# The scan of the tensor product in four parts over eight components, with its flags in the PSUM bank of the frame

## The chip, the cores and the metric

The kernel is one program on one NeuronCore of a Trainium2 chip. The core has five engines with queues of their own: TensorE (matmuls), VectorE, ScalarE, GpSimd and SyncE (it issues DMAs); they wait for each other by semaphores. The metric is the time of one execution on the device in microseconds (us), as the median of several runs.

## The reference

Two layers of a graph network on 12,500 nodes with 32 features and 400,000 edges, which come sorted by their target `dst`. The first layer is attention over each node's edges. The second, where the change lies, is an equivariant tensor product: each edge has a radial weight `R` (a network of 64 hidden units on the edge's weight) and a direction `Y`; the features of the source node are multiplied with both, and the messages are summed over the edges of each target.

```python
def layer(x, f):
    return x + f(maximum(layernorm(x), 0))

# layer 1: attention
scores = einsum('ehd,ehd->eh', q[dst], k[src]) / sqrt(8)
e = exp(scores - segment_max(scores, dst)[dst])
out = segment_sum(e * v[src], dst) / segment_sum(e, dst) @ Wo

# layer 2: tensor product; 8 scalars and 8 vectors a node = 32 components
R = relu(abs_distances[:, None] @ w1 + b1) @ w2 + b2       # [E, 384]
Y = spherical_harmonics(rel_vec)
Fj = features[src]
for each pair of orders (lo, li) and each lf:
    msg[lo] += norm * einsum('euv,ef,evi,ofi->euo', R, Y[lf], Fj[li], C[lo, lf, li])
out = zeros.at[dst].add(msg)
```

## The kernel before

The sorted edges are cut into 128 rows, one a partition, of 3132 slots. A chunk is 54 slots of every partition, 6912 edges; there are 58 chunks. The program has five parts, one after the other: a prologue (layer norm and tables), attention over the chunks, the nodes' attention result, the tensor product over the chunks, and the nodes' sums. In both edge parts GpSimd gathers the source rows of a chunk by 54 indirect DMAs, one a slot. The sum over a target's edges is a scan along the slots: `run = same * run + seed`, where the flag `same` is 1 if an edge has the target of the edge before it. The attention part makes these flags and keeps them for all slots in `same_all`.

In the tensor product (`tensor_product`) a chunk has 9 steps (`s`, 0 to 8) of 6 slots:

- TensorE: `radial` (L930, L931) gives the radial weights of 3 slots by 6 matmuls into PSUM `psR`, two groups a step; `sums` (L941, L944) adds up the products by matmuls with the identity into `psS`. Its last matmuls (L944) wait for the fold of the step. In its program step `s` is two radial groups for step `s+1`, then the sums of `s`; each radial group waits for the half of the products two groups before it, which frees its half of `psR`.
- VectorE: `products` (L1203, two halves), then pieces of other work, then `fold` (L1212). The pieces are set by two tables, `before` and `ahead`: in steps 1 to 4 the chunk before is finished (turned out of the edge's frame with the axes, L1221; seeds, L1232; in step 4 the scan, L1240), in steps 5 to 8 the next chunk is prepared (turned into the frame, L1178, and L1173).
- ScalarE: `red` (L1043) reads the sums of each step out of PSUM and so frees `psS`; `hidden` (L979, L982) in steps 0, 3 and 6; `show_axes` (L987) copies the 9 numbers of each edge's frame into the bank `psF`, in step 0 for finishing the chunk before and in step 4 for preparing the next; `flags` (L1014) spreads the 54 flags over the 32 components in SBUF tile `same_c4`; `store` (L1020) writes the scanned sums out; in step 0 the list of sources for the chunk after next is loaded (L1046), which GpSimd's gather (L915) waits for.

A scan runs over 55 columns a component: column 0 holds the running value of the chunk before in `seed` and a 0 in the flags, so all components lie in one flat line. Before, one scan takes 16 components, 880 elements. `seed`, `run` and the flags have the same shape. VectorE's and ScalarE's instructions run in the order of the program; nothing plans them anew.

Of the kernel before, what the change touches and what calls it, by code (L numbers as in the profile page):

```python
# [35 lines left out]
P = 128  # L36
# [360 lines left out]
def attention(nc, a, k):  # L397

    with ExitStack() as ctx:
# [40 lines left out]
        with nc.Block() as block:  # L440
# [84 lines left out]
            def _(vec):  # L525
# [14 lines left out]
                with vec.Fori(0, PAIRS) as i:  # L540
                    step = chain(vec, vec_done, base + i * (2 * steps))
                    for b in range(2):
# [13 lines left out]
                        step(v.tensor_copy(k["same"][:, bass.ds(at, T)], same[:, 1:T1]))  # L556
# [223 lines left out]
def tensor_product(nc, a, k):  # L780
# [11 lines left out]
    with ExitStack() as ctx:  # L792
# [24 lines left out]
        seed, same_c, run = sb("seed", [P, D, T1]), sb("same_c4", [P, D, T1]), k["run"]  # L817
# [7 lines left out]
        psF = pb("psF", [P, 512])  # L825
        axes = psF[:, 0:9 * T].rearrange("p (t n i) -> p t n i", n=3, i=3)
# [15 lines left out]
        with nc.Block() as block:  # L842
# [126 lines left out]
            def _(act):  # L969
# [35 lines left out]
                def seed_scalars(b, c):  # L1005

                    act.wait_ge(sum_free, c * SPC + SPC + 2)
                    act.wait_ge(scanned, c * 2 + 1)
                    nc.scalar.activation(seed[:, 0:VU, 1:T1], red[b][:, :, 0:VU].rearrange("p t u -> p u t"), ACT.Copy).then_inc(seeded, 1)

                def flags(c, at):

                    act.wait_ge(scanned, c * 2 + 1)
                    nc.scalar.activation(same_c[:, :, 1:T1], spread_front(k["same"][:, bass.ds(at, T)], D), ACT.Copy).then_inc(flags_ready, 1)  # L1014

                def store(c, at):

                    act.wait_ge(scanned, c * 2 + 3)
# [15 lines left out]
                def body(i, first, last):  # L1034
                    for b in range(2):
# [3 lines left out]
                        for s in range(SPC):  # L1039
                            if s == 0:  # L1040
                                act.wait_ge(red_free, c + 1)
                            act.wait_ge(sum_ready, c * SPC + s + 1)
# [7 lines left out]
                            if s == 4 and more:  # L1050
                                act.wait_ge(frame_here[1 - b], (c + b) * 8 + 16)
                                show_axes(1 - b, c * 2 + 1, False)
                            if s == 5 and not (first and b == 0):
                                store(c - 1, at - T)
                            if s == 5:
                                flags(c, at)
# [8 lines left out]
                seed_scalars(1, CHUNKS - 1)  # L1065
                store(CHUNKS - 1, SLOTS - T)
# [3 lines left out]
            def _(vec):  # L1070
# [11 lines left out]
                step(v.memset(same_c[:, :, 0:1], 0.0))  # L1082
# [131 lines left out]
                def finish(step, b, c, n, copies):  # L1214
# [14 lines left out]
                    elif n == 4:  # L1229
                        vec.wait_ge(scanned, c * 2 + 1)  # L1230
# [3 lines left out]
                    else:  # L1234
                        if n == 5:
# [3 lines left out]
                        lo = (n - 5) * (D // 2)  # L1239
                        v.tensor_tensor_scan(flat(run, lo, lo + D // 2), flat(same_c, lo, lo + D // 2),  # L1240
                                             flat(seed, lo, lo + D // 2), 0.0, ALU.mult, ALU.add).then_inc(scanned, 1)
# [110 lines left out]
def gnn_kernel(nc, a):  # L1352
    with ExitStack() as ctx:
# [11 lines left out]
        k["same"] = sb("same_all", [P, SLOTS])  # L1365
# [46 lines left out]
```

## Time and profile before

| | us |
|---|---|
| median of 3 runs | 12407.65 (12392.9 to 12410.75) |
| the profiled execution | 12396.98 |
| its span, first to last instruction | 12395.1 |
| GpSimd busy | 6675.9 (54%) |
| VectorE busy | 5081.9 (41%) |
| TensorE matmuls busy | 4041.2 (33%) |
| ScalarE busy | 2017.9 (16%) |

No engine is busy throughout, so the shares don't tell the bound; the slices of the span show GpSimd at 7 tenths in the attention part and at 3 to 5 in the tensor product, which lies from about 5068 us to 12236 us. There the page shows for each engine a stretch in each chunk without work. The chain that ended last reaches back only through the last hundred microseconds, the nodes' sums. So the stage is read from its waits, its stretches and its timelines.

### The profile page before, as it was taken

The numbers are of one execution on the slowest core, as the hardware profiler recorded it, in microseconds if no ns is written. First come the engines' busy times: TensorE is split into PE (matmuls) and PEld (weight loads), VectorE is DVE, ScalarE is ACT, GpSimd is POOL, SyncE is SP. The second block draws the span as 40 slices with busy tenths as digits, with TensorE's granted clock in tenths as the row PEclk, the third lists the DMA queues.
The fourth block names the chain that finished last, engine by engine and source line by source line (L and its number), as shares of the span: only waits on it lengthen the run. The fifth ranks groups of instructions, "written<-read, shape, count | busy, mean of one in ns | idle before, by whom it ended". The sixth has DMA issues, their size and how long they took to land. (4 is left out here: it accounts for less than half of the span.)

```text
span 12395.1 us, 70608 instructions
## 1 busy us (share of the span) xinstructions
PE 4041.2 (33%) x20406; PEld 3051.2 (25%) x20406; DVE 5081.9 (41%) x4758; ACT 2017.9 (16%) x2056; POOL 6675.9 (54%) x6677
## 2 busy tenths in 40 slices
PE   1000000000000000364645555554646455555544
PEld 0000000000000000243434344343434343443433
DVE  2233333333333332354545445454545454544544
ACT  0111112111111110011111111111111111111111
POOL 6777777777777775534343434434343434343343
PEclk5555555555555555677777777777777777777777
DMA  5111112111111111122222212121212122221211
GB/s 212 51 54 54 54 54 61 54 54 55 54 54 54 54 57 39 39 56 48 55 49 55 49 50 54 48 56 44 60 44 57 47 55 50 55 49 48 56 47 44
DMA packets 416998, 691.52 MB, mean 56 GB/s; under 512 B 170350, under 2 KB 247902, under 8 KB 405070
## 3 DMA queue, kind: packets, MB, share of 16 engines
q1 hardware_dynamic: 174376, 356.79, 11.0%
q0 software_dynamic: 213216, 166.16, 6.5%
q10 hardware_dynamic: 29382, 168.33, 3.3%
q14 instruction: 19, 0.16, 0.0%
q8 instruction: 5, 0.08, 0.0%
HBM read 345.81 MB, written 190.98 MB: 43 GB/s over the span
## 5 line engine op out<-in xcount | busy, mean ns | idle before, releaser
L915 POOL DMA_INDIRECT feat<-scratch_h,src x3132 | 2979.2, 951 | 4211.2 <-DMA src<-in_src 3274.0
L483 POOL DMA_INDIRECT kv<-scratch_kv,src_i x3132 | 3292.3, 1051 | 1079.2 <-issue 1065.5
L1203 DVE TENSOR_TENSOR prod<-psR,ops 128x1536 f32<-128x1536 f32 x1044 | 1790.6, 1753 | 3379.5 <-remote 2334.9
L941 PE MATMUL psS<-prod,ident 128*128 128x192 f32 x11136 | 2031.4, 342 | 2497.1 <-ACT red L1043 2420.7
L941 PEld LDWEIGHTS psS<-prod,ident 128*128 128x128 f32 x11136 | 1959.0, 201 | 2660.4 <-issue 2597.2
L700 PE MATMUL psA<-ident,tail 128*36 128x128 f32 x3 | 0.8, 413 | 4540.5 <-DVEq L725 4540.5
L930 PE MATMUL psR<-whigh,stack 128*128 128x512 f16 x3132 | 1239.7, 396 | 437.0 <-issue 385.4
L931 PE MATMUL psR<-wlow,capped 128*128 128x512 f16 x3132 | 1244.0, 397 | 317.5 <-issue 315.9
L1043 ACT ACTIVATE red<-psS,scales 128x192 f32<-128x192 f32 x522 | 219.4, 420 | 5899.2 <-remote 3925.3
L700 PEld LDWEIGHTS psA<-ident,tail 128*36 128x36 f32 x3 | 0.3, 127 | 4541.2 <-DVEq L725 4541.1
L589 DVE TENSOR_TENSOR qk<-psQ,kv 128x1728 f32<-128x1728 f32 x58 | 113.6, 1958 | 1387.8 <-DMA kv<-scratch_kv,src_i 1387.8
L509 ACT ACTIVATE psD<-decay 128x1980 f32<-128x1980 f32 x58 | 107.4, 1851 | 3035.8 <-issue 2991.8
L944 PE MATMUL psS<-prod,ident 128*128 128x192 f32 x2784 | 553.8, 327 | 56.0 <-issue 55.6
L930 PEld LDWEIGHTS psR<-whigh,stack 128*128 128x128 f16 x3132 | 307.5, 98 | 825.8 <-issue 454.0
L931 PEld LDWEIGHTS psR<-wlow,capped 128*128 128x128 f16 x3132 | 308.1, 98 | 734.8 <-issue 437.6
L944 PEld LDWEIGHTS psS<-prod,ident 128*128 128x128 f32 x2784 | 468.8, 190 | 54.4 <-issue 53.1
L1212 DVE TENSOR_TENSOR prod<-prod 128x576 f32<-128x576 f32 x522 | 357.9, 686 | 2.2
L1221 DVE TENSOR_TENSOR parts<-red,psF 128x1296 f32<-128x1296 f32 x174 | 256.0, 1499 | 194.1 <-ACT psF L987 194.1
L585 DVE TENSOR_TENSOR_SCAN psQ<-psQ,qseed 128x1760 f32<-128x1760 f32 x58 | 222.2, 3831 | 246.6 <-issue 246.4
L1178 DVE TENSOR_TENSOR parts<-feat,psF 128x1296 f32<-128x1296 f32 x174 | 256.0, 1500 | 137.6 <-ACT psF L987 137.4
L516 ACT ACTIVATE out<-sums 128x1944 f32<-128x1944 f32 x58 | 220.2, 3796 | 458.7 <-issue 435.2
L1173 DVE TENSOR_REDUCE ops<-parts 128x432 f32<-128x1296 f32 x174 | 279.0, 1633 | 0.3 <-issue 0.3
(253 smaller groups left out, 3992.7 us busy)
## 6 DMA issues: line engine op xcount, KB each, us to landing
units<-in_wT SPq DMA_DIRECT2D x348, 288.0 KB
scratch_state<-out ACTq DMA_DIRECT2D x58, 1080.0 KB
scratch_qexp<-zeros ACTq DMA_DIRECT2D x32, 1566.0 KB
kv<-scratch_kv,src_i POOLq DMA_INDIRECT x3132
qin<-scratch_qexp SPq DMA_DIRECT2D x58, 864.0 KB
feat<-scratch_h,src POOLq DMA_INDIRECT x3132
stack<-high SPq DMA_DIRECT2D x348, 144.0 KB
stack<-low SPq DMA_DIRECT2D x348, 144.0 KB
```

Source lines behind the costliest of these rows:

```text
L483: nc.gpsimd.indirect_dma_start(kv[b][:, t, :], None, a["kv"], bass.IndirectOffsetOnAxis(ap=src_i[b][:, t:t + 1].bitcast(U32), axis=0)).the ...
L585: step(v.tensor_tensor_scan(flat(qrun), flat(qrun), flat(qseed), 0.0, ALU.mult, ALU.add))
L915: nc.gpsimd.indirect_dma_start(feat[b][:, t, :], None, a["h2"], bass.IndirectOffsetOnAxis(ap=src_i[b][:, t:t + 1].bitcast(U32), axis=0)).t ...
L930: nc.tensor.matmul(psR[:, g % 2, t, :], stack[:, slot, at:at + P], whigh[:, :], start=True, stop=False)
L931: last_mm = nc.tensor.matmul(psR[:, g % 2, t, :], capped[:, slot, at:at + P], wlow[:, :], start=False, stop=True)
L941: nc.tensor.matmul(psS[:, 0:GC].rearrange("p (x u) -> p x u", u=VU), ident[:, :], prod[r][:, :, j, :], start=(n == 0), stop=False)
L944: last_mm = nc.tensor.matmul(psS[:, 0:GC].rearrange("p (x u) -> p x u", u=VU), ident[:, :], prod[r][:, :, j, :], start=False, stop=(j == F ...
L1173: return v.tensor_reduce(ops[b][:, :, n + 1, VU:JC], parts[:, :, n, :].rearrange("p t (i u) -> p t u i", i=3), axis=AX.X, op=ALU.add)
L1178: step(v.tensor_tensor(parts[:, :, n, :].rearrange("p t (i u) -> p t i u", i=3), feat[b][:, :, VU:D].rearrange("p t (i u) -> p t i u", i=3 ...
L1203: v.tensor_tensor(prod[r][:, half * TRI * KINDS:(half + 1) * TRI * KINDS, :, :], psR[:, g % 2, :, :].rearrange("p t (x j u) -> p (t x) j u ...
L1212: v.tensor_tensor(prod[r][:, :, 0:FOLDS[s], :], prod[r][:, :, 0:FOLDS[s], :], prod[r][:, :, JC // 2:JC // 2 + FOLDS[s], :], ALU.add).then_ ...
L1221: step(v.tensor_tensor(parts[:, :, n, :].rearrange("p t (o u) -> p t o u", o=3), red[b][:, :, (n + 1) * VU:(n + 2) * VU].rearrange("p t (o ...
```

## The change

The flags of a chunk are spread over 8 components in place of 32 and lie in `psF`, the PSUM bank that holds the axes: 8 x 55 = 440 of its 512 numbers, where the axes take 486. The scan becomes four scans of 8 components, which all read these flags. Since axes and flags share the bank, they take turns on ScalarE: the flags of a chunk are written in step 4 of the next chunk, ahead of the `red` of that step, after VectorE has read the axes (`axes_read`); the axes for the next chunk then follow ahead of the `red` of step 5, after the four scans (`scanned`). Before, the flags were written in step 5 of their own chunk into a tile of SBUF. The attention part now keeps 55 flags a chunk, with the 0 of column 0, so that no memset is needed. The semaphore `scanned` counts four scans a chunk.

```diff
@@ attention
-                        step(v.tensor_copy(k["same"][:, bass.ds(at, T)], same[:, 1:T1]))
+                        step(v.tensor_copy(k["same"][:, bass.ds(i * 2 + b, 1), :].rearrange("p c t -> p (c t)"), same[:, :]))
@@ tensor_product
-        seed, same_c, run = sb("seed", [P, D, T1]), sb("same_c4", [P, D, T1]), k["run"]
+        seed, run = sb("seed", [P, D, T1]), k["run"]
...
+        same_c = psF[:, 0:VU * T1].rearrange("p (c t) -> p c t", t=T1)
         axes = psF[:, 0:9 * T].rearrange("p (t n i) -> p t n i", n=3, i=3)
@@ ScalarE
-                def flags(c, at):
-
-                    act.wait_ge(scanned, c * 2 + 1)
-                    nc.scalar.activation(same_c[:, :, 1:T1], spread_front(k["same"][:, bass.ds(at, T)], D), ACT.Copy).then_inc(flags_ready, 1)
+                def flags(c, reads):
+
+                    act.wait_ge(axes_read, reads)
+                    nc.scalar.activation(same_c, spread_front(k["same"][:, bass.ds(c, 1), :].rearrange("p c t -> p (c t)"), VU), ACT.Copy).then_inc(flags_ready, 1)
...
+                            if s == 4 and not (first and b == 0):
+                                flags(c - 1, c * 2 + 1)
+                            if s == 5 and more:
+                                act.wait_ge(scanned, c * KINDS + 1)
+                                act.wait_ge(frame_here[1 - b], (c + b) * 8 + 16)
+                                show_axes(1 - b, c * 2 + 1, False)
                             act.wait_ge(sum_ready, c * SPC + s + 1)
...
-                            if s == 4 and more:
-                                act.wait_ge(frame_here[1 - b], (c + b) * 8 + 16)
-                                show_axes(1 - b, c * 2 + 1, False)
                             if s == 5 and not (first and b == 0):
                                 store(c - 1, at - T)
-                            if s == 5:
-                                flags(c, at)
...
                 seed_scalars(1, CHUNKS - 1)
+                flags(CHUNKS - 1, CHUNKS * 2)
@@ VectorE
-                step(v.memset(same_c[:, :, 0:1], 0.0))
...
-                        lo = (n - 5) * (D // 2)
-                        v.tensor_tensor_scan(flat(run, lo, lo + D // 2), flat(same_c, lo, lo + D // 2),
-                                             flat(seed, lo, lo + D // 2), 0.0, ALU.mult, ALU.add).then_inc(scanned, 1)
+                        for kind in range((n - 5) * 2, (n - 5) * 2 + 2):
+                            lo = kind * VU
+                            v.tensor_tensor_scan(flat(run, lo, lo + VU), flat(same_c, 0, VU),
+                                                 flat(seed, lo, lo + VU), 0.0, ALU.mult, ALU.add).then_inc(scanned, 1)
...
-        k["same"] = sb("same_all", [P, SLOTS])
+        k["same"] = sb("same_all", [P, CHUNKS, T + 1])
```

ScalarE's program before, in the second chunk, from `hidden` of step 3 to `scalars` of step 5 (`red<-psS` is the `red` of a step, `psF<-frame` the axes, `out<-run` the store; in brackets the semaphores that an instruction waits for):

```order
L979 ACTIVATE units<-units,b,w 128x1152 [waits w_here1]
L982 ACTIVATE high<-units 128x1152 [waits stacked1,units_ready]
L1043 ACTIVATE red<-psS,scales 128x192 [waits sum_ready]
L987 ACTIVATE psF<-frame 128x486 [waits axes_read,frame_here0]
L1043 ACTIVATE red<-psS,scales 128x192 [waits sum_ready]
L1020 ACTIVATE out<-run 128x1728 [waits stored4,scanned]
L1022 DMA scratch_state<-out 128x1728 [waits run_copied]
L1014 ACTIVATE same_c<-same_all 128x32x54 [waits scanned]
L996 ACTIVATE ops<-feat 128x54x2x8 [waits ops_free,feat_here0]
```

The same place of ScalarE's program now (lines are 7 further on from the old ones at `red`):

```order
L980 ACTIVATE units<-units,b,w 128x1152 [waits w_here1]
L983 ACTIVATE high<-units 128x1152 [waits stacked1,units_ready]
L1015 ACTIVATE psF<-same_all 128x440 [waits axes_read]
L1050 ACTIVATE red<-psS,scales 128x192 [waits sum_ready]
L988 ACTIVATE psF<-frame 128x486 [waits axes_read,frame_here0,scanned]
L1050 ACTIVATE red<-psS,scales 128x192 [waits sum_ready]
L1021 ACTIVATE out<-run 128x1728 [waits stored4,scanned]
L1023 DMA scratch_state<-out 128x1728 [waits run_copied]
L997 ACTIVATE ops<-feat 128x54x2x8 [waits ops_free,feat_here0]
```

The flags moved from behind the store of step 5 to between `hidden` of step 3 and the `red` of step 4; the axes stay between the `red` of step 4 and that of step 5, and wait for the scans too.

VectorE's program before, in the second chunk, step 4 and the start of step 5 (`prod<-psR,ops` are the products, `prod<-prod` the fold, `run<-` the scan, `parts<-feat,psF` the first of the components):

```order
L1203 TENSOR_TENSOR prod<-psR,ops 128x1536 [waits radial_ready]
L1240 SCALAR_TENSOR_TENSOR run<-same_c,seed 128x880 [waits flags_ready4,run_copied,seeded,vec_done4]
L1240 SCALAR_TENSOR_TENSOR run<-same_c,seed 128x880 [waits vec_done4]
L1212 TENSOR_TENSOR prod<-prod 128x24x16 [waits prod_done]
L1203 TENSOR_TENSOR prod<-psR,ops 128x1536 [waits radial_ready,sum_free]
L1203 TENSOR_TENSOR prod<-psR,ops 128x1536 [waits radial_ready]
L1178 TENSOR_TENSOR parts<-feat,psF 128x54x24 [waits axes_ready,feat_here0]
```

The same place of VectorE's program now:

```order
L1205 TENSOR_TENSOR prod<-psR,ops 128x1536 [waits radial_ready]
L1243 SCALAR_TENSOR_TENSOR run<-psF,seed 128x440 [waits flags_ready4,run_copied,seeded,vec_done4]
L1243 SCALAR_TENSOR_TENSOR run<-psF,seed 128x440
L1243 SCALAR_TENSOR_TENSOR run<-psF,seed 128x440 [waits vec_done4]
L1243 SCALAR_TENSOR_TENSOR run<-psF,seed 128x440
L1214 TENSOR_TENSOR prod<-prod 128x24x16 [waits prod_done]
L1205 TENSOR_TENSOR prod<-psR,ops 128x1536 [waits radial_ready,sum_free]
L1205 TENSOR_TENSOR prod<-psR,ops 128x1536 [waits radial_ready]
L1180 TENSOR_TENSOR parts<-feat,psF 128x54x24 [waits axes_ready,feat_here0]
```

Nothing moved on VectorE; two scans became four, which read the bank `psF`. The wait for `flags_ready4` stood there before too, for flags that were written a chunk earlier.

## Rows read from the trace of the kernel before

**Rows 1.** Waits, 5571 to 11992 us: total, times, longest, in us.
```profile
ACT red L1043 <- remote: 3574.0, 77, 71.2
POOL feat L915 <- DMA src<-in_src: 2982.0, 51, 61.1
...
DVE prod L1203 <- remote: 2071.8, 124, 56.8
...
DVE parts L1178 <- ACT psF L987: 121.6, 44, 3.3
```

**Rows 2.** Timeline of GpSimd: start, duration in us, instruction, idle time before it.
```profile
8090.19 0.94 POOL L915 DMA_INDIRECT feat<-scratch_h,src  x1 [59.56 <-DMA src<-in_src]
...
8156.62 0.94 POOL L915 DMA_INDIRECT feat<-scratch_h,src  x1 [0.30 <-issue]
...
8216.08 0.94 POOL L915 DMA_INDIRECT feat<-scratch_h,src  x1 [58.53 <-DMA src<-in_src]
```

**Rows 3.** Stretches: length, busy us of PE, PEld, DVE, ACT, POOL, clock, DMA, GB/s.
```profile
8096.00:8165.00 69.00, 11.20 (x44) 5.72 (x41) 11.45 (x8) 0.68 (x2) 46.62 (x50) 0.56 0.11 22
8172.00:8213.30 41.30, 41.30 (x232) 33.09 (x231) 36.49 (x27) 14.78 (x17) 0.00 (x0) 1.00 0.34 93
```

**Rows 4.** Timeline of ScalarE, chunk 24.
```profile
8087.44 0.42 ACT L1043 ACTIVATE red<-psS,scales 128x192 f32<-128x192 f32 x1 [6.40 <-PE psS L944]
...
8164.66 0.42 ACT L1043 ACTIVATE red<-psS,scales 128x192 f32<-128x192 f32 x1 [68.32 <-remote]
...
8171.78 0.42 ACT L1043 ACTIVATE red<-psS,scales 128x192 f32<-128x192 f32 x1 [6.70 <-PE psS L944]
...
8173.55 1.16 ACT L982 ACTIVATE high<-units 128x1152 f16<-128x1152 f32 x1
...
8179.24 0.57 ACT L987 ACTIVATE psF<-frame 128x486 f32<-128x486 f32 x1
...
8213.32 0.42 ACT L1043 ACTIVATE red<-psS,scales 128x192 f32<-128x192 f32 x1 [6.39 <-PE psS L944]
```

**Rows 5.** Timeline of VectorE, chunk 24, steps 4 and 5.
```profile
8169.45 3.87 DVE L1240 TENSOR_TENSOR_SCAN run<-same_c,seed 128x880 f32<-128x880 f32 x2
8173.23 0.53 DVE L1212 TENSOR_TENSOR prod<-prod 128x384 f32<-128x384 f32 x1
8173.68 3.42 DVE L1203 TENSOR_TENSOR prod<-psR,ops 128x1536 f32<-128x1536 f32 x2
8179.84 1.50 DVE L1178 TENSOR_TENSOR parts<-feat,psF 128x1296 f32<-128x1296 f32 x1 [2.74 <-ACT psF L987]
```

**Rows 6.** Groups of instructions: busy us, mean ns of one, idle before.
```profile
L1240 DVE TENSOR_TENSOR_SCAN run<-same_c,seed 128x880 f32<-128x880 f32 x116 | 224.1, 1975 | 0.0
...
L585 DVE TENSOR_TENSOR_SCAN psQ<-psQ,qseed 128x1760 f32<-128x1760 f32 x58 | 222.2, 3831 | 246.6 <-issue 246.4 <-DVE frame_out L580 0.2
...
L595 DVE TENSOR_TENSOR_SCAN peak<-pen_c,score 128x220 f32<-128x220 f32 x58 | 35.8, 617 | 7.3
...
L1014 ACT ACTIVATE same_c<-same_all 128x1728 f32 x54 | 88.9, 1646 | 35.0 <-ACT out L1020 35.0
...
L987 ACT ACTIVATE psF<-frame 128x486 f32<-128x486 f32 x115 | 66.2, 575 | 10.4 <-issue 10.4
```

**Rows 7.** Timeline of TensorE, chunk 24, steps 3 to 5.
```profile
8165.21 5.56 PE L941 MATMUL psS<-prod,ident 128*128 128x192 f32 x20 [47.58 <-ACT red L1043]
...
8178.07 0.81 PE L944 MATMUL psS<-prod,ident 128*128 128x192 f32 x4
...
8178.72 0.38 PE L930 MATMUL psR<-whigh,stack 128*128 128x512 f16 x1
...
8181.31 3.41 PE L941 MATMUL psS<-prod,ident 128*128 128x192 f32 x20
```

**Rows 8.** A stretch of another chunk, columns as in rows 3.
```profile
5953.00:5964.00 11.00, 4.81 (x26) 4.33 (x27) 3.31 (x3) 0.42 (x1) 8.26 (x10) 1.00 0.23 51
```

More of the change, by code:

```diff
@@ L1007, in seed_scalars @@
                     act.wait_ge(sum_free, c * SPC + SPC + 2)
-                    act.wait_ge(scanned, c * 2 + 1)
+                    act.wait_ge(scanned, c * KINDS + 1)
                     nc.scalar.activation(seed[:, 0:VU, 1:T1], red[b][:, :, 0:VU].rearrange("p t u -> p u t"), ACT.Copy).then_inc(seeded, 1)
-                def flags(c, at):
-                    act.wait_ge(scanned, c * 2 + 1)
-                    nc.scalar.activation(same_c[:, :, 1:T1], spread_front(k["same"][:, bass.ds(at, T)], D), ACT.Copy).then_inc(flags_ready, 1)
+                def flags(c, reads):
+                    act.wait_ge(axes_read, reads)
+                    nc.scalar.activation(same_c, spread_front(k["same"][:, bass.ds(c, 1), :].rearrange("p c t -> p (c t)"), VU), ACT.Copy).then_inc(flags_ready, 1)
                 def store(c, at):
-                    act.wait_ge(scanned, c * 2 + 3)
+                    act.wait_ge(scanned, c * KINDS + KINDS + 1)
                     act.wait_ge(stored, c * 16 + 16)
@@ L1041, in body @@
                                 act.wait_ge(red_free, c + 1)
+                            if s == 4 and not (first and b == 0):
+                                flags(c - 1, c * 2 + 1)
+                            if s == 5 and more:
+                                act.wait_ge(scanned, c * KINDS + 1)
+                                act.wait_ge(frame_here[1 - b], (c + b) * 8 + 16)
+                                show_axes(1 - b, c * 2 + 1, False)
                             act.wait_ge(sum_ready, c * SPC + s + 1)
@@ L1229, in finish @@
                     elif n == 4:
-                        vec.wait_ge(scanned, c * 2 + 1)
+                        vec.wait_ge(scanned, c * KINDS + 1)
                         step(v.tensor_copy(seed[:, :, 0], run[:, :, T]), hold=False)
```

## Prediction

> **What bounds the kernel now.** Three views were read in this order: the waits of the tensor product, then a table of stretches of one chunk, then the timelines of ScalarE, VectorE, TensorE and GpSimd through that chunk. The reader is to see from the first that the engines take turns. In a window of 6421 us GpSimd waits 51 times for the list of sources, 2982.0 us in all [rows 1]: so 51 chunks stand there, a chunk takes 6421 / 51 = 125.9 us, and GpSimd is idle for 2982.0 / 51 = 58.5 us of it, before its gather. In the same window ScalarE's `red` waits 3574.0 us and VectorE's `prod` 2071.8 us, each about once a chunk for something up to 71.2 and 56.8 us long [rows 1].
>
> The timelines tell what alternates. The chunk numbered 24 is followed throughout (from its `red` of step 0 at 8087.44 to the next at 8213.32 [rows 4] it takes 125.88 us, the mean). Its gather of 54 rows starts at 8090.19, its last starts at 8156.62, and the next gather starts at 8216.08, after 58.53 us of waiting for the list [rows 2]. While it runs the others come almost to rest: from 8096 to 8165 TensorE is busy 11.20 us of 69, VectorE 11.45, ScalarE 0.68 [rows 3]. The `red` of step 2 ends the rest at 8164.66, 7.1 us after the last gather's end at 8157.56 [rows 2, 4]. Why they rest I cannot read; the rows show only that they do, in every chunk. From there the chunk runs to the next `red` of step 0 at 8213.32 [rows 4], which lets ScalarE load the next list, and 2.76 us later the next gather starts [rows 2]. The gather is 67.4 us, the return 7.1, the run of steps 2 to 0 48.7, the list 2.8: 125.9 together. These follow one another, so what lengthens the run of 48.7 us lengthens the chunk by as much. In it TensorE is busy 41.30 us of 41.30 from step 3 on [rows 3]: it never waits, and every wait put into it there is paid in full.
>
> **The change part by part.** *Flags on ScalarE.* Before, the flags of a chunk were spread in step 5 of that same chunk, a whole chunk before their scan; the scan follows VectorE's products at 8169.45 with no idle time [rows 5]. Now the flags go into the bank of the axes, in step 4 of the next chunk, between `hidden` of step 3 and the `red` of step 4, and the scan in the same step 4 waits for them. On ScalarE the `red` of step 3 starts at 8171.78 and the last instruction of `hidden` runs 8173.55 to 8174.71 [rows 4]. So the flags cannot start until 5.2 us after VectorE wants them. Their copy has 440 elements: from 575 ns for 486 elements and 1646 for 1728 [rows 6] an element costs 0.862 ns, so 440 take 575 - 46 x 0.862 = 535 ns. Bounds are 440/486 of 575, 0.52 us, and 0.575. With 0.04 us for the step from one instruction to the next they end at 8175.28, and VectorE's wait, which is new, ends at 8175.3: 5.85 us. Queued behind it on VectorE are the fold of step 4, the products of step 5 and the components; TensorE waits for fold and products.
>
> *Four scans in place of two.* A scan of 880 elements takes 1975 ns, one of 1760 that reads and writes PSUM 3831 [rows 6]; the line through both gives 2.11 ns an element and 119 ns fixed, so 1.047 us for 440. That PSUM flags cost no more per element is read from the second row. Two in a row take 3.87 us where their sum is 3.95, so 0.08 us overlap each time [rows 5, 6]; four take 4 x 1.047 - 3 x 0.08 = 3.95 us. Lower bound: half a scan each, 4 x 0.987 - 0.24 = 3.71. Upper: the 617 ns that another scan takes for 220 elements [rows 6], doubled, 4 x 1.234 - 0.24 = 4.70. I take 3.95, from the two rows with this operation's size.
>
> *The sum on VectorE.* The scans run 8175.3 to 8179.25. The old offsets are kept: the fold starts 0.09 before the scans end, the products 0.45 after the fold's start, and they take 3.42 [rows 5]. So fold 8179.16, products 8179.61 to 8183.03, components at 8183.0. Before, the components started at 8179.84, after 2.74 us in which VectorE waited for the axes [rows 5]. That idle time is the cover, 2.4 us in the mean (121.6 / 51) [rows 1]; it is used up, and 8183.0 - 8179.84 = 3.1 to 3.2 us are left. The axes themselves come in time: the fold ends at 8179.69, the last four sum matmuls take 0.81 [rows 7], so the `red` of step 4, 0.42 long, ends by 8181.0 and the axes, 0.57 long, by 8181.6 [rows 4].
>
> *The sum on TensorE.* The two radial groups of step 5 took 8178.72 to 8181.31, 1.30 each [rows 7]. Each needs one half of the products: the first starts at 8181.4, the second at 8183.05 and ends at 8184.35. The sums of step 5 so start at 8184.35 where they started at 8181.31 [rows 7]: 3.04 late. The two engines agree, and behind this point TensorE has no idle time to give back.
>
> *What costs nothing.* The flags' old copy, 1.65 us [rows 6], leaves step 5 of ScalarE; TensorE did not wait there, so nothing is gained, 0 to 1.1 us a chunk as bounds (1.646 - 0.535). The copy of 55 flags for 54 in the attention stage, and a memset less, are below 0.1 us a chunk, and lie in a stage that waits for its own gather. No list, gather or stack transfer is moved.
>
> *Sum.* In chunks 1 to 55, 3.1 us each: 170.5. The last two chunks have no gather beside them; I charge them half a chunk's loss between them, 1.5, an estimate. 12,396.98 + 172 = 12,569 for the profiled execution; the median of the runs shown lies 10.7 above it, so the forecast is 12,580. With the bounds a chunk loses 2.85 (3.71 for the scans) to 3.9 (4.70), and 1.75 if all of ScalarE's 1.1 were given back too: 12,505 to 12,624.
>
> TensorE will now stand still three times within 5 us: about 1.6 us before the last sums of step 4, 0.9 before the first radial group and 0.4 before the second. The nearest row is milder than feared: from 5953 to 5964 TensorE was busy 4.81 us of 11, and the granted clock there is 1.00, the 2.4 GHz level [rows 8]. The Trainium skill, "TensorE: Matmul & The Clock Gate", section "A second HAM failure mode: psum-queue depth-cycling", tells of the opposite: small idle times between groups of matmuls let the clock swing between half and full. By that rule the time would be that of the first rival; by the row it stays at the forecast, and the row decides here.
>
> **The rivals.** *The clock falls as well.* The same wait, but its idle times bring the 1.2 GHz level back in each chunk. For it: after each rest the first 20 sum matmuls, largely at that level, take 5.56 us, and 3.41 at the full one [rows 7]. Against it: the stretch from 5953, idle for more than half of its time at 1.00 [rows 8]. Price: 2.15 us for the sums of step 5, up to 2.6 more for two radial groups at half speed; 3.4 a chunk in the middle, 55 x 3.4 = 187, so 12,767. A few such chunks, say one in eight, add 23 and lie in the forecast's range.
>
> *The wait is hidden.* If the end of the rest or the start of the next gather hung on something that does not follow the `red` of step 0, the 3.1 us would vanish in it: 12,408. For it: over half of the period is not TensorE's or VectorE's work. Against it: the list's wait ends each time 2.8 us after that `red` [rows 2, 4].
>
> *Faster.* If ScalarE sets the pace in step 5, the shorter copy gives back 1.1 us a chunk, 61 in all: 12,347. It decides only if the flags are ready before VectorE ends its products of step 4, at 8169.5; as ScalarE's order stands, the `red` at 8171.78 and 2.9 us of `hidden` come first [rows 4]. And TensorE's 41.30 of 41.30 [rows 3] leave no wait that ScalarE causes.
>
> **How the numbers follow.** The forecast has a chance of 0.81, the clock in each chunk 0.08, hidden 0.06, faster 0.05. A difference below 0.2% (25 us) can't be told from none. Slower takes the first two and gets 0.89, same 0.06, faster 0.05. The range for 8 in 10 is 12,535 to 12,665: below, half a chunk's gain on ScalarE; above, the upper bound of the scans with some chunks at the lower clock.
>
> **What would show it.** In the profile after: 4 scans a chunk near 1.05 us; the first waits for ScalarE's `psF` about 5.8 us in each chunk; VectorE's components no longer wait for the axes; TensorE gets about 3 us of idle time in steps 4 and 5, and the run from `red` 2 to `red` 0 grows from 48.7 to about 51.8, with the gather's 67.4 and the return as they are. If the scan starts without idle time, the forecast is wrong at its first step; if it waits and the period stays at 125.9, at the step that lets nothing be given back; if the granted clock falls within the run, the first rival holds.

## The result and the profile after

The changed kernel takes 12,574.31 us (median of 6 runs, 12,559.14 to 12,589.29), the kernel before 12,400.28 in the 6 runs beside them: a ratio of 1.014, 95% interval 1.0127 to 1.0153. It is slower by 174 us, within the range, 6 us from the forecast. The profiled execution took 12,580.57 us; its span is 12,577.4, where that of before was 12,395.1.

The groups of instructions show the new forms (busy us in all, mean ns of one, idle time just before them and what ended it). The scan's and the flags' answer to [rows 6], the components' to the last of [rows 1].

```profile
L1243 DVE TENSOR_TENSOR_SCAN run<-psF,seed 128x440 f32<-128x440 f32 x232 | 230.1, 1054 | 317.6 <-ACT psF L1015 317.5
...
L1015 ACT ACTIVATE psF<-same_all 128x440 f32 x54 | 28.6, 529 | 0.0
...
L1180 DVE TENSOR_TENSOR parts<-feat,psF 128x1296 f32<-128x1296 f32 x174 | 255.9, 1501 | 4.9 <-ACT psF L988 4.9
```

The scan had no idle time before; now it has 317.6 us, ended by the flags' copy. The components' wait for the axes has all but gone. The waits of the window 5574 to 12168 us, which holds 51 chunks again, say how often (total, times, longest in us; they answer to [rows 1]):

```profile
ACT red L1050 <- remote: 3610.7, 84, 69.7
POOL feat L916 <- DMA src<-in_src: 3150.8, 51, 64.3
...
DVE run L1243 <- ACT psF L1015: 293.5, 51, 7.7
...
PE psS L945 <- DVE prod L1214: 79.1, 51, 1.6
```

The new wait comes in each of the 51 chunks, 293.5 / 51 = 5.75 us. TensorE waits for VectorE's fold in each too, which it did not before. GpSimd waits 61.8 us a chunk for its list where it waited 58.5: that is the longer run, seen from the engine that starts the next gather.

One chunk, numbered 25, in three timelines (start, duration in us, engine, line; in brackets the idle time before and what ended it). First VectorE, to be laid beside [rows 5]:

```profile
8379.66 3.97 DVE L1243 TENSOR_TENSOR_SCAN run<-psF,seed 128x440 f32<-128x440 f32 x4 [6.65 <-ACT psF L1015]
8383.55 0.53 DVE L1214 TENSOR_TENSOR prod<-prod 128x384 f32<-128x384 f32 x1
8383.99 3.42 DVE L1205 TENSOR_TENSOR prod<-psR,ops 128x1536 f32<-128x1536 f32 x2
8387.32 1.50 DVE L1180 TENSOR_TENSOR parts<-feat,psF 128x1296 f32<-128x1296 f32 x1
```

Then ScalarE, to be laid beside [rows 4]: the `red` of step 3, the flags, the `red` of steps 4 and 5, that of step 6 and the next chunk's first.

```profile
8376.18 0.42 ACT L1050 ACTIVATE red<-psS,scales 128x192 f32<-128x192 f32 x1 [6.93 <-PE psS L945]
...
8378.93 0.52 ACT L1015 ACTIVATE psF<-same_all 128x440 f32 x1
8385.09 0.42 ACT L1050 ACTIVATE red<-psS,scales 128x192 f32<-128x192 f32 x1 [5.63 <-PE psS L945]
...
8393.20 0.42 ACT L1050 ACTIVATE red<-psS,scales 128x192 f32<-128x192 f32 x1 [7.22 <-PE psS L945]
...
8400.02 0.42 ACT L1050 ACTIVATE red<-psS,scales 128x192 f32<-128x192 f32 x1 [1.42 <-PE psS L945]
...
8420.79 0.42 ACT L1050 ACTIVATE red<-psS,scales 128x192 f32<-128x192 f32 x1 [6.39 <-PE psS L945]
```

Step 4 takes 8385.09 - 8376.18 = 8.91 us and step 5 8.11; before they took 7.14 and 6.81 in chunk 24. From `red` 3 to `red` 6 it is 23.84 us, where it was 20.77; behind that the steps are what they were. TensorE, to be laid beside [rows 7]:

```profile
8378.57 4.06 PE L942 MATMUL psS<-prod,ident 128*128 128x192 f32 x24
8384.14 0.92 PE L945 MATMUL psS<-prod,ident 128*128 128x192 f32 x4 [1.50 <-DVE prod L1214]
8385.81 0.39 PE L931 MATMUL psR<-whigh,stack 128*128 128x512 f16 x1 [0.75 <-DVE prod L1205]
...
8387.47 0.39 PE L931 MATMUL psR<-whigh,stack 128*128 128x512 f16 x1 [0.20 <-DVE prod L1205]
...
8388.78 3.41 PE L942 MATMUL psS<-prod,ident 128*128 128x192 f32 x20
```

It stands still three times within 5 us, each time for VectorE. The sums of step 5 start 8388.78 - 8376.18 = 12.60 us behind the `red` of step 3; in [rows 4, 7] it was 8181.31 - 8171.78 = 9.53. That is 3.07 us more.

Over chunks 2 to 55, taken from the timelines of ScalarE and GpSimd in the same way, the mean chunk goes from 125.92 to 129.28 us. The list is as it was (2.71 and 2.69), the gather too (67.50 and 67.52); the return grew from 6.89 to 7.26, with a scatter of 1.6 in both; the run grew from 48.82 to 51.81, scatter 0.5. So 2.99 of the 3.36 us lie in the run, all of them in steps 4 and 5 (+1.81 and +1.28; step 3 became 0.09 shorter).

The granted clock in the run of chunk 25 (columns as in [rows 3]):

```profile
8376.20:8420.40 44.20, 41.75 (x231) 32.82 (x230) 39.05 (x30) 13.94 (x17) 0.00 (x0) 1.00 0.33 87
```

TensorE is idle for 2.45 us of this stretch, and the clock stays at 1.00, the 2.4 GHz level. Between `red` 3 and `red` 6 it is 1.00 in all of the chunks 2 to 55.

### The profile page after: what moved, and what is told of

Its sections match the earlier page's. It is cut to its first block and busy times, and to the rows that moved or that the text cites. A ratio compares the mean times of both kernels' runs of the same rounds, so it can differ in the third digit from the quotient of the medians.

```text
span 12577.4 us, 70777 instructions
## 1 busy us (share of the span) xinstructions
PE 4087.8 (33%) x20406; PEld 3038.5 (24%) x20406; DVE 5087.1 (40%) x4873; ACT 1957.7 (16%) x2056; POOL 6678.6 (53%) x6677
## 5 line engine op out<-in xcount | busy, mean ns | idle before, releaser
L1243 DVE TENSOR_TENSOR_SCAN run<-psF,seed 128x440 f32<-128x440 f32 x232 | 230.1, 1054 | 317.6 <-ACT psF L1015 317.5
```

Of the source, the lines that this page charges most:

```text
L1243: v.tensor_tensor_scan(flat(run, lo, lo + VU), flat(same_c, 0, VU), flat(seed, lo, lo + VU), 0.0, ALU.mult, ALU.add).then_inc(scanned, 1)
```

## The experiments

The experiments ran in four groups, each on one chip, with runs of the kernel before between them. That kernel's median was 12,295 us beside the first three experiments, 12,265 beside the next four, 12,323 beside the next four and 12,466 beside the last, so ratios are compared and not times.

**Flags earlier.** The changed kernel, with the flags ahead of the `red` of step 3:

```
-                            if s == 4 and not (first and b == 0):
+                            if s == 3 and not (first and b == 0):
                                 flags(c - 1, c * 2 + 1)
```

> The changed kernel with one edit: ScalarE writes the flags ahead of the red of step 3 (during the gather's rest, when the axes have been read), not ahead of the red of step 4. Bank, four scans, order of axes and scans all as in the change. Theory (the cost is the flags' late place): the first scan of a chunk follows the products of step 4 with no wait, VectorE waits about 2.4 us for the axes again, the run from red 2 to red 0 goes back from 51.8 to 48.8 us, the time to 12,400 (12,375 to 12,430). Rival (four scans that read PSUM flags, or the shared bank, cost the 3.0 us): the time stays at 12,574.

Measured: 12,298.41 us, ratio 1.0006 (0.9992 to 1.0019). The groups:

```profile
L1180 DVE TENSOR_TENSOR parts<-feat,psF 128x1296 f32<-128x1296 f32 x174 | 255.7, 1498 | 80.6 <-ACT psF L988 80.5
...
L1243 DVE TENSOR_TENSOR_SCAN run<-psF,seed 128x440 f32<-128x440 f32 x232 | 229.5, 1052 | 0.0
```

The scan waits for nothing and the components wait for the axes again, as before the change. Flags in PSUM, four scans and the bank used in turn are all still there; the loss is gone. It is the place of the copy in ScalarE's stream that costs.

**Late flags alone.** The kernel before, its flags of 32 components in SBUF and two scans, with the copy moved to step 4 of the next chunk, ahead of its `red`:

```
-                            if s == 5:
-                                flags(c, at)
+                            if s == 4 and not (first and b == 0):
+                                flags(c - 1, at - T)
```

> The kernel before with one edit: the flags, still spread over 32 components into their tile in SBUF, are written where the change puts them, in step 4 of the next chunk ahead of the red. Two scans as before, bank of the axes not shared. Theory: the late place alone costs, and by the longer copy more than in the change: 1.65 us in place of 0.53, so the scan waits about 6.6 us in the mean, the run grows by 2.99 + 1.1 - 0.1 = 4.0 us, 55 x 4.0 = 220, so 12,620 (12,590 to 12,650). Rival (four scans or PSUM flags cost): 12,400, as before.

Measured: 12,476.56 us, ratio 1.0133 (1.0106 to 1.016), 182 us. The late place alone costs about what the whole change does. The size is 38 us below what was expected, and the interval of the ratio (130 to 197 us) leaves the expected 220 out. Chunk 25, ScalarE and VectorE:

```profile
8316.91 0.42 ACT L1045 ACTIVATE red<-psS,scales 128x192 f32<-128x192 f32 x1 [7.33 <-PE psS L944]
...
8319.67 1.63 ACT L1014 ACTIVATE same_c<-same_all 128x1728 f32 x1
```
```profile
8321.49 3.88 DVE L1241 TENSOR_TENSOR_SCAN run<-same_c,seed 128x880 f32<-128x880 f32 x2 [3.29 <-ACT same_c L1014]
```

Here VectorE waits 3.29 us only (5.05 in the mean of the 49 chunks in which the gather ends ahead of the `red` of step 3; 6.6 was expected), and yet the `red` of step 6 comes 24.84 us behind that of step 3, 4.07 late. The length of the wait is no measure of the loss; what is comes with the dose below.

In this run the granted clock falls as well, as the prediction's first rival has it. Chunk 25 and chunk 41, from `red` 3 to `red` 6 (columns as in [rows 3]):

```profile
8316.90:8341.70 24.80, 21.51 (x117) 16.35 (x116) 21.51 (x16) 9.91 (x9) 0.00 (x0) 1.00 0.33 95
10338.80:10364.90 26.10, 23.25 (x117) 16.97 (x118) 23.95 (x18) 9.91 (x9) 0.00 (x0) 0.93 0.33 90
```

In chunk 41 TensorE stands still for 1.11 us ahead of the last sums of step 4 and for 0.75 ahead of the next radial group; the matmuls of that group then take up to 0.63 us each where they take 0.38 in chunk 25, so a part of the stretch is at the 1.2 GHz level. In chunk 25 the idle times are 2.25, 0.75 and 0.20 us and the clock stays at 1.00, so these idle times alone don't tell which chunk is hit. It is 28 of the 49 chunks, at a mean clock of 0.87 or 0.93, and they take 0.3 to 1.95 us more between the two `red` than the others. In the changed kernel, whose scan starts 1.05 us earlier, it is none of 54.

The whole chunk loses less than these steps do. From `red` 3 to `red` 6 the 49 chunks take 25.42 us in the mean, where the kernels with the flags earlier and with four scans alone, on the same chip, take 21.28 and 21.02: 4.1 to 4.4 us. The chunk takes 127.37, where those take 123.99 and 124.41: 3.0 to 3.4 us. About 1 us a chunk came back outside these steps, and why isn't shown.

**Four scans alone.** The kernel before with four scans and flags for 8 components in SBUF, written where they were:

```
-        seed, same_c, run = sb("seed", [P, D, T1]), sb("same_c4", [P, D, T1]), k["run"]
+        seed, same_c, run = sb("seed", [P, D, T1]), sb("same_c4", [P, VU, T1]), k["run"]
...
-                        lo = (n - 5) * (D // 2)
+                        for kind in range((n - 5) * 2, (n - 5) * 2 + 2):
+                            lo = kind * VU
```

> The kernel before with one edit: four scans of 8 components, whose flags are spread over 8 components only, in SBUF, and written at their old place in step 5 of their own chunk. Theory: four scans take about 0.1 us more than two and lie under VectorE's wait for the axes (2.4 us), ScalarE's 1.1 us less in step 5 is worth nothing: 12,400, within 25 us of before. Rival 1 (the four scans cost): towards 12,574. Rival 2 (ScalarE sets the pace in step 5): up to 61 us faster, 12,340.

Measured: 12,280.77 us, ratio 0.9994 (0.9977 to 1.001). A scan takes 1053 ns and waits for nothing. Neither the four scans nor ScalarE's shorter copy (564 ns for 1646) can be seen in the time.

**A dose.** The changed kernel with the flags between `red` and `hidden` of step 3:

```
-                            if s == 4 and not (first and b == 0):
-                                flags(c - 1, c * 2 + 1)
+                            if s == 3 and not (first and b == 0):
+                                flags(c - 1, c * 2 + 1)
```

> The changed kernel with the flags' copy between the red and the hidden of step 3, where it stood behind both. A dose: the flags end some 2.5 us sooner, so the scan waits about 3.2 us in place of 5.7, and before the products of step 5 VectorE has 2.4 us of idle time that take it up. Theory (a wait costs what is left of it behind that cover and the four scans' 0.08 us): 0.5 to 0.9 us a chunk are left, 25 to 50 us, a ratio of 1.002 to 1.004 to the kernel before. Against it, hidden of step 3 comes 0.55 us later, which TensorE's radial groups of a later step may see. Rival (any wait of VectorE there is paid in full, without cover): 3.2 us a chunk, ratio 1.014. Rival (the cost is not the wait but that the flags lie in PSUM): nothing changes, ratio 1.014.

Measured: 12,314.36 us, ratio 1.0047 (1.002 to 1.0074), 49 us. The price lies between none and the full one, as the cover would have it. In chunk 25, ScalarE and then VectorE, and VectorE's scan of chunk 24:

```profile
8256.85 0.42 ACT L1048 ACTIVATE red<-psS,scales 128x192 f32<-128x192 f32 x1 [6.88 <-PE psS L945]
8257.17 0.53 ACT L1015 ACTIVATE psF<-same_all 128x440 f32 x1
...
8278.26 0.42 ACT L1048 ACTIVATE red<-psS,scales 128x192 f32<-128x192 f32 x1 [1.44 <-PE psS L945]
```
```profile
8254.48 3.42 DVE L1205 TENSOR_TENSOR prod<-psR,ops 128x1536 f32<-128x1536 f32 x2 [55.37 <-remote]
8257.91 3.96 DVE L1243 TENSOR_TENSOR_SCAN run<-psF,seed 128x440 f32<-128x440 f32 x4
...
8134.83 3.96 DVE L1243 TENSOR_TENSOR_SCAN run<-psF,seed 128x440 f32<-128x440 f32 x4 [4.59 <-ACT psF L1015]
```

In chunk 25 the scan doesn't wait at all, because VectorE's products end just as the flags are there, and steps 3 to 5 still take 21.41 us, 0.64 above 20.77. In chunk 24 it waits 4.59 us and starts at the same place, 1.06 us behind the `red` of step 3. In 38 of the 50 chunks in which the gather ends ahead of that `red`, the flags hold the scan up; the mean wait over the 50 is 1.82 us, where 3.2 was expected. So these kernels were read once more by where the first scan starts, counted from the `red` of step 3, against the time from that `red` to the one of step 6. Both come from the timelines, over chunks 2 to 55, without those in which the rest itself falls into these steps:

| kernel | first scan behind `red` 3, us | `red` 3 to `red` 6, us |
|---|---|---|
| before | below 0.3 in 47 chunks | 20.77 in all 47 |
| flags earlier | below 0.3 in 30 chunks | 20.77 in all 30 |
| dose | 1.07 (median of 50) | 21.42 (median) |
| after | 3.53 (3.48 to 3.58, 54 chunks) | 23.88 |
| late flags alone | 4.58 to 4.67 (the 21 chunks that the clock doesn't lengthen) | 24.84 to 24.93 |

With four scans the right column is 20.35 plus the left one: in the changed kernel with a scatter of 0.001 us over 54 chunks. With two scans it is 20.25 plus the left one. Below 0.42 us (0.52 with two scans) it stays at 20.77. It holds as well where no flag is late: with the flags earlier VectorE comes out of the rest so late in some chunks that the scan starts up to 2.89 us behind the `red`, and the three steps then take 23.23 us. Chunks above these sums are all ones in which the granted clock between the two `red` is below 1.00: 28 in the late flags alone, 8 of 52 with the flags earlier, 3 of 50 in the dose, none in the kernel before and the changed one. At the full clock the price in these steps is therefore how far the scans start behind the `red` of step 3, less 0.42 us. That is the prediction's cover in another form: in [rows 4, 5], with two scans, the scan starts 2.33 us ahead of that `red` and VectorE later has 2.74 idle, and 2.74 - 2.33 = 0.41, which is 0.11 short of the 0.52. The late flags' 24.84 is above the changed kernel's 23.88 because their copy is 1.11 us longer (1.63 and 0.52), which puts the scan 1.05 later; two scans for four take 0.1 off.

**Half a gather.** Both kernels with only the first 27 of 54 source rows of a chunk gathered, zeros in the rest:

```
-                        for t in range(T):
+                        for t in range(T // 2):
```

> The kernel before with only the first 27 of the 54 source rows of each chunk gathered; the rest of the tile of features holds zeros. Theory (list, gather, return and run follow one another, so each is paid in full): 54 gathers stand 1.25 us apart, so a chunk gets 27 x 1.25 = 33.7 us shorter, 125.9 to 92.2, with the run as it was (48.8 us from the red of step 2 to the red of step 0, or 53 to 56 from the last gather's end). Of 56 chunks that is 1,890 us: about 10,510 where the kernel before takes 12,400. Rival (the end of the rest hangs on something other than the gather, a chunk of 125.9 us set elsewhere): the time falls by less than half of that.

> The changed kernel with the same 27 of 54 source rows gathered, the rest zeros. Theory: what the change costs lies in the run behind the rest, so it stays 3.0 us a chunk whatever the length of the gather: 165 to 175 us above the kernel before with half of the gathers, a ratio of 1.016 to that one, the scan's wait 5.7 us a chunk and steps 4 and 5 at 9.0 and 8.1 us. Rival (the price hangs on the gather or on the next one's start, and a shorter gather brings it forward or hides it): the difference to the other one goes to below 60 us, or doubles.

Measured: 10,250.91 us for the kernel before with half (ratio 0.8367, 0.8339 to 0.8395, to the kernel before), 10,443.88 for the changed one with half (0.8527, 0.85 to 0.8555). The gather of a chunk fell from 67.5 to 33.9 us and the chunk from 125.9 to 89.0: the gather is paid in full, and a little more (2,014 us in place of 1,890). 57 us of the 2,014 lie ahead of the first `red` of the stage (5,068.3 us before, 5,011.5 now), which the 1,890 did not count. The traces of the two are from different chips, so the rest isn't split further. The change still costs 193 us there. Its first scan lies 3.53 us behind the `red` of step 3 and the three steps take 23.88 us, to the hundredth as with the whole gather. So the price has nothing to do with the gather's length. The profiled executions of the two lie 178 us apart; the rest of the 193 is the scatter of the runs.

**One plain load.** The kernel before with one load of as many bytes for each chunk in place of 54 indirect ones; it loads the first 54 nodes of each partition and not the sources' rows.

```
-                        for t in range(T):
-                            nc.gpsimd.indirect_dma_start(
-                                feat[b][:, t, :], None, a["h2"],
+                        nc.gpsimd.dma_start(feat[b][:, :, :].rearrange("p t c -> p (t c)"),
+                                            a["h2"].rearrange("(p b) c -> p (b c)", b=BLOCKS)[:, 0:T * D])
```

> The kernel before with one plain load for each chunk in place of the gather of 54 rows: it loads the first 54 nodes of each partition in place of the sources' rows, as many bytes, by one instruction of GpSimd. What is asked is why the other engines rest during the gather. Theory (the 54 indirect transfers of GpSimd make them rest): the rest goes, a chunk takes the run and little more, some 60 to 66 us, and the kernel about 8,800 to 9,100 us. Rival (they rest because the data is not there, 67 us of transfer whatever issues it): the chunk stays above 100 us.

Measured: 8,853.18 us in one run. **GpSimd busy** is the same kernel with 54 memsets of GpSimd behind each load.

> The kernel with one plain load a chunk in place of the gather (it loads the first 54 nodes of each partition, not the sources' rows), and behind that load 54 memsets of GpSimd, each of 900 elements and some 0.8 to 1 us long, one after another. GpSimd is so busy about as long as with the gather, without its indirect transfers. Theory (the indirect transfers make the others rest, not that GpSimd is busy): the chunk stays at 64 to 68 us and the kernel at 8,850 to 9,100 us. Rival (a busy GpSimd slows the others): the chunk goes back to 110 us or more, the kernel above 11,400.

Measured: 8,856.63 us in one run. One chunk of each, columns as in [rows 3], the plain load first:

```profile
6520.10:6584.20 64.10, 63.17 (x350) 49.54 (x349) 60.78 (x43) 20.23 (x25) 0.53 (x1) 1.00 0.39 101
```
```profile
6523.10:6587.20 64.10, 63.16 (x349) 49.50 (x348) 60.79 (x43) 20.21 (x24) 46.33 (x55) 1.00 0.39 101
```

The rest is gone: a chunk is 64.1 us, TensorE busy for 63.2 of them at 1.00. A GpSimd that is busy for 46.33 us of the 64.1 with memsets changes nothing. So it is the indirect transfers that make the others rest, not a busy GpSimd and not the bytes. What in them does it, their number, their issue by GpSimd or their scattered rows, the two runs don't separate.

**What the run goes by.** If TensorE sets the pace of the run, more rows folded by VectorE should take work from it, and VectorE's work should be moved into the rest first. Three kernels on the kernel before: the order alone, the folds alone, both.

```
-FOLDS = (3, 2, 3) * PACKS
+FOLDS = (7, 7, 7) * PACKS
...
-before = {1: (0, 1), 2: (2,), 3: (3, 4), 4: (5, 6)}
-ahead = {5: (0,), 6: (1, 2), 7: (3,), 8: (4,)}
+before = {1: (0, 1), 2: (2,), 3: (3, 4, 5, 6)}
+ahead = {3: (0, 1, 2, 3, 4)}
```

(The first pair of lines is the folds, the rest the order, which also puts ScalarE's axes, scalars and turned for the next chunk ahead of the `red` of step 2.)

> The kernel before with VectorE's scans and the components of the next chunk moved into step 3, behind the products of that step and so into the rest, and ScalarE's axes, scalars and turned ahead of the red of step 2. VectorE has some 17 us less to do in the run. Theory (TensorE alone bounds the run; it had no idle time there): nothing or little is won, the ratio 0.992 to 1.00. Rival (VectorE's work bounds the run, since every wait put into it was paid): 4 us a chunk or more, ratio below 0.982.

> The kernel before with 7 rows folded by VectorE in every step, where it folds 3, 2 and 3: TensorE has 9 sums a step left of 13 or 14, each 0.33 us by the trace, so its step falls from 6.82 to about 5.5; VectorE's fold grows from 0.75 to about 1.8 us. Theory (with that VectorE bounds the run: 7 steps of 3.42 + 1.8 and 14 to 17 us of scans, parts and sums are 50 to 53 us): 1 to 4 us a chunk slower, ratio 1.005 to 1.02. Rival (TensorE bounds it still): 7 x 1.3 = 9 us a chunk less, ratio 0.96.

> Both edits: VectorE's scans and components in step 3, in the rest, and 7 rows folded in every step. Theory (the chunk is list, gather, return and run; what lies in the rest costs nothing, and the run goes at the slower of TensorE, 5.5 us a step, and VectorE, 5.2): the run of 48.8 us falls to about 39.5, 9 us a chunk, 510 us in all, ratio 0.955 to 0.965. Rival (the work put into the rest goes so slowly there that it lengthens the return): a ratio of 0.98 or above, with a longer time from the last gather to the red of step 3.

Measured: order 12,224.94 us, ratio 0.9933 (0.9907 to 0.9958), as expected. Folds 10,552.72 us, ratio 0.8575 (0.8555 to 0.8594), where 1.005 to 1.02 was expected. Both 11,017.17 us, ratio 0.8947 (0.8932 to 0.8962), where 0.96 was expected and 0.98 was the rival. Two expectations fell, and by a lot. What fell with them is that the rest comes with the gather whatever the others do. The gather of chunk 24 before, and then with the folds (columns as in [rows 3]):

```profile
8090.20:8157.60 67.40, 17.00 (x77) 10.62 (x75) 17.25 (x12) 2.51 (x3) 51.20 (x54) 0.61 0.18 39
```
```profile
7293.80:7370.70 76.90, 47.81 (x209) 34.16 (x207) 59.23 (x37) 15.60 (x16) 60.67 (x54) 0.86 0.35 84
```

With 7 folded rows TensorE does 209 matmuls beside the gather where it did 77. The gather gets longer (74.8 us in the mean for 67.5), but the chunk falls to 92.4. How the rest begins in the kernel before is seen on TensorE some 15 us into that gather:

```profile
8107.66 0.61 PE L930 MATMUL psR<-whigh,stack 128*128 128x512 f16 x1 [0.83 <-issue]
8109.35 0.58 PE L931 MATMUL psR<-wlow,capped 128*128 128x512 f16 x1 [1.08 <-issue]
8111.44 0.59 PE L930 MATMUL psR<-whigh,stack 128*128 128x512 f16 x1 [1.51 <-issue]
8113.54 0.59 PE L931 MATMUL psR<-wlow,capped 128*128 128x512 f16 x1 [1.51 <-issue]
```

Matmuls that otherwise follow each other in 0.22 us come one in 1.7 to 2.1, waiting for nothing that the profile shows. In the kernel before, each of the 54 gathers has two or more such matmuls in a row, with over 0.5 us of idle time ahead of each; with the folds none has. The reading, not shown so far, was that TensorE runs short of instructions there, and that a loop of 180 matmuls in place of 232 is short enough to be kept.

**A long loop.** The folds of 7, TensorE's loop written three times as long:

```
-                with pe.Fori(0, TWO_PACKS - 1) as i:
-                    body(i, False)
+                with pe.Fori(0, TWO_PACKS // 3 - 1) as j:
+                    for k in range(3):
+                        body(j * 3 + k, False)
```

> The kernel with 7 folded rows in every step, with TensorE's loop written three times as long: 18 steps and 540 matmuls in its body, run 28 times, where it has 6 steps and 180 matmuls (232 in the kernel before), run 86 times. Every engine does the same work in the same order. Theory (the rest is TensorE short of instructions: while GpSimd gathers, matmuls come one in 1.4 to 2.8 us with 'issue' ahead of them, and a body of 180 matmuls is short enough not to be brought in anew on each pass, one of 232 isn't): the rest comes back, matmuls again go one in 1.4 to 2.8 us some 60 to 75 matmuls into the gather, the chunk at 110 to 126 us and the ratio at 0.93 or above. Rival (fewer and shorter sums, or VectorE's longer folds, end the rest, whatever the length of the loop): the ratio stays at 0.85 to 0.87.

Measured: 11,291.47 us, ratio 0.9061 (0.9024 to 0.9097): between the two. Chunk 24's gather and that of chunk 41:

```profile
7618.70:7691.30 72.60, 35.43 (x154) 25.89 (x153) 43.68 (x28) 8.45 (x11) 56.38 (x54) 0.76 0.26 56
9372.90:9445.00 72.10, 37.54 (x167) 27.24 (x166) 43.54 (x27) 12.75 (x13) 55.90 (x54) 0.79 0.29 69
```

The loop's length counts: nothing else in the program differs (the chip does, by 1% in the kernel before), and a chunk takes 105.7 us for 92.4. But TensorE still does twice the matmuls of before beside the gather (156 in the mean of 54 gathers, 78 before), and the slow single ones did not return in any of them; in their place whole steps come late. The instructions' supply can be a part of the rest and is not shown to be all of it. Why seven folded rows end most of it stays open.

## Why the prediction was right

*The first step, flags late,* held in each chunk: 5.85 us of new wait were forecast, 5.75 measured. Put as the place of the scan behind the `red` of step 3 it was 8175.3 - 8171.78 = 3.52; the 54 chunks have 3.53.

*The sizes* of the new operations came out of the old rows: a scan of 440 elements 1.047 us against 1054 ns, the flags' copy 535 ns against 529. That flags in PSUM cost a scan nothing is shown by the pair of 1053 ns (SBUF) and 1054 (PSUM).

*The cover* of 2.4 to 2.74 us was used up: the components' idle time fell from 121.6 us in 51 chunks [rows 1] to 4.9 in all. *The sum* forecast 3.04 to 3.2 us a chunk; the run has 2.99 more, and steps 3 to 5 in the changed kernel 3.11 above 20.77. By the starts of the three groups TensorE lost 1.67, 1.02 and 0.36 us, where 1.6, 0.9 and 0.4 stood in the forecast as idle time. Of these 3.05 us, 2.45 are idle time; the other 0.6 can be put together by an estimate: behind each stop a matmul lacks the 0.16 us by which it otherwise overlaps the one before (0.38 long, 0.22 apart), and the last four sums take 0.92 for 0.81.

*What costs nothing* cost nothing: four scans 0.9994, and the shorter copy gives nothing back, since the flags put earlier reach 1.0006 and not a gain. *Nothing is given back* in the changed kernel: the list and the gather are as they were, and the period grew by all of the run's loss. In the late flags alone, on another chip, about 1 us a chunk was.

*Where it missed* in size: the return was to stay and grew by 0.37 us a chunk, which is within what its scatter of 1.6 leaves over 54 chunks. The last two chunks lost 2.0 us where 1.5 were charged. And the 10.7 us added for the median were no property of the kernel: with 6 runs in place of 3 its median lay 3.3 above the profiled execution, and the changed kernel's lies 6.3 below its own. These partly cancel: the two profiled executions differ by 183.6 us where the sum had 172, the medians by 174. That the forecast came within 6 us of the median is in part luck; of the difference between the profiled executions the sum missed some 12 us. Two readings were loose: `red` and `prod` wait 77 and 124 times in 51 chunks and not once in each, which no term uses, and half of ScalarE's 61 us would put the lower end of the range 30 us below the forecast, not 45.

*The rivals.* The clock did not fall: 1.00 in the run, and the step lengths of chunks 2 to 55 scatter by 0.05 us or less from step 4 on. But this rival was not far off: with the late flags alone, whose scan starts 1.05 us later, it fell in 28 of 49 chunks, and with the flags earlier, on the same chip, in 8 of 52. The Trainium skill, "TensorE: Matmul & The Clock Gate", section "A second HAM failure mode: psum-queue depth-cycling", tells of a clock that swings between half and full where small idle times lie between groups of matmuls. The trace of the changed kernel, with three of them (1.50, 0.75 and 0.20 us in chunk 25) in each chunk, doesn't agree, and the row shown decides. In the late flags alone the clock did fall in those 28 chunks, but chunk 25 there kept it through longer idle times, so that they are the cause isn't shown. The wait was not hidden. The gain on ScalarE decides nothing even where the flags are early.

*What the prediction could not read,* why the others rest, it could leave out, since rest and gather were the same in both kernels. With 7 folded rows the same edit would meet a chunk that runs beside its gather; its price there was not tried. The kernel before with these folds, 10,552.72 us against 12,322.53, is the fastest of the runs that gather every row, faster than both kernels compared.

## What to carry to other kernels

A wait that is added to one engine is priced by where the work behind it starts against the engine that sets the pace, less the idle time that it had there, as long as the granted clock stays up: one number from the old trace (here 0.52 us behind a `red`, 0.42 with four scans) and one from the new order of instructions. When an operation moves to another place in an engine's stream, read what stands ahead of it there, to the instruction; the same copy one step earlier cost nothing. And a long rest of all engines beside a transfer should be probed before it is taken as given: changing what the resting engine has to do was worth ten times the change under study.

## What the runs showed of the hardware

- Indirect transfers of GpSimd bring the other engines to rest: 125.9 us a chunk with 54 of them, 64.1 with one plain load of as many bytes, and 64.1 with that load and 46.33 us of memsets.
- How far depends on what the other engines are given to do. TensorE does 78 matmuls beside a gather before, 208 with seven folded rows (means of 54 gathers). Its loop's length has a part in it: 156 with the same folds and the loop three times as long. So has the order of VectorE's and ScalarE's work: 102 with the order alone.
- In the rest TensorE's single matmuls wait for nothing that the profile names, 0.8 to 1.5 us each in the rows shown.
- A gather takes longer where the others keep working: 74.8 us for its 54 transfers with seven folded rows, in place of 67.5.
- Between the `red` of steps 3 and 6 a lower granted clock lengthened 28 of 49 chunks in the late flags alone and 8 of 52 with the flags earlier, both on one chip; in the changed kernel it was at 1.00 in all of 54, on another. What decides it stays open.
- A scan of 440 elements takes 1053 ns with its flags in SBUF and 1054 with them in PSUM.
